# A graph layer and an attention layer on eight cores: values on four column quarters, row sums from ScalarE, and VectorE's work in another order

**Trace summary.** One profiled execution on the slowest core, in us unless ns is written; L12 is line 12 of the kernel. 1 busy time (PEld: TensorE's weight loads), 2 busy tenths in 40 slices (PEclk: granted clock), 3 DMA queues, 4 the chain that ended last, 5 costly groups with the idle time before them and its releaser, 6 DMA issues.

```text
span 330.6 us, 6476 instructions; the slowest of 8 cores (327.8 to 330.6 us)
## 1 busy us (share of the span) xinstructions
PE 294.4 (89%) x2488; PEld 259.0 (78%) x2488; DVE 250.1 (76%) x543; ACT 202.0 (61%) x298; POOL 83.9 (25%) x93
## 2 busy tenths in 40 slices
PE   0699849478999999999999999898999999999786
PEld 0589739478999999999999998565767677688576
DVE  1887799759999999999899567767777878733572
ACT  1145688717778887787888851236667576775150
POOL 5234899910000000000000000400997000000210
PEclk9999979979999999999999999979999999999999
DMA  6969916988233443422000000007000000000000
GB/s 111 257 96 189 241 66 199 294 101 274 91 97 123 145 145 127 145 65 96 17 18 2 0 2 1 0 2 254 2 2 1 2 3 2 0 2 3 0 2 32
DMA packets 14162, 26.52 MB, mean 80 GB/s; under 512 B 3762, under 2 KB 11826, under 8 KB 12082
## 3 DMA queue, kind: packets, MB, share of 16 engines
q1 hardware_dynamic: 14132, 26.11, 29.0%
HBM read 25.85 MB, written 0.26 MB: 79 GB/s over the span
## 4 chain that ended last, share of the span: by engine, by line
PE 64%; DVE 12%; POOL 8%; issue 5%; DMA 5%; ACT 4%; SPq 0%; DVEq 0%; ACTq 0%; POOLq 0%
PE pa L521 18%; PE pt L437 10%; PE pa L625 9%; PE pq L610 6%; PE pq L457 5%; PE pq L437 5%; PE pt L568 3%; DMA att<-in_L_gnn_attn 3%; ACT edge L793 2%; DMA bkr<-in_L_gnn_bk 2%; PE pt L556 2%; PE pt L722 2%; DVE edge_mask L927 2%; PE pa L731 2%; DVE ring L1027 2%
## 5 line engine op out<-in xcount | busy, mean ns | idle before, releaser
L521 PE MATMUL pa<-proj_a,weight_a 128*128 128x256 f32 x256 | 75.7, 296 | 2.7 <-issue 1.4
L521 PE MATMUL pa<-proj_b,weight_a 128*128 128x256 f32 x256 | 73.0, 285 | 0.0
L521 PE MATMUL pa<-proj_a,weight_b 128*128 128x256 f32 x256 | 73.0, 285 | 0.0
L521 PEld LDWEIGHTS pa<-proj_a,weight_a 128*128 128x128 f32 x256 | 49.6, 194 | 3.2 <-issue 1.6
L521 PEld LDWEIGHTS pa<-proj_b,weight_a 128*128 128x128 f32 x256 | 49.8, 195 | 0.0
L521 PEld LDWEIGHTS pa<-proj_a,weight_b 128*128 128x128 f32 x256 | 49.6, 194 | 0.0
L950 DVE TENSOR_TENSOR weight_b<-pq,weight_a 128x1024 fp32r<-128x1024 f32 x32 | 39.1, 1221 | 4.4 <-ACT weight_a L785 4.4
L395 POOL TENSOR_TENSOR brstd<-own_var,minus_half 128x1 f32<-128x1 f32 x16 | 8.8, 552 | 131.5 <-DVE own_var L980 131.5
L855 ACT ACTIVATE ring<-ring,least 128x1024 f32<-128x1024 f32 x32 | 37.1, 1159 | 8.2 <-DVE least L1027 8.2
L941 DVE CUSTOM_DVE_ANT_0 edge<-s_row,edge_mask 128x2048 f32<-128x2048 f32 x16 | 38.3, 2392 | 1.1 <-ACT s_row L745 1.0
L785 ACT CAST weight_a<-pq 128x1024 fp32r<-128x1024 f32 x32 | 32.5, 1017 | 9.8 <-PE pq L437 9.5
(11 more groups left out here) (166 smaller groups left out, 526.4 us busy)
## 6 DMA issues: line engine op xcount, KB each, us to landing
adj_in<-in_adj SPq DMA_DIRECT2D x16, 1024.0 KB, 6.2
x_in_rows<-in_x SPq DMA_DIRECT2D x4, 512.0 KB, 10.5
x_tile<-in_x SPq DMA_DIRECT2D x16, 128.0 KB, 2.4
w<-in_L_gnn_W SPq DMA_DIRECT2D x2, 1024.0 KB, 7.0
w<-in_L_gnn_W SPq DMA_DIRECT2D x1, 256.0 KB, 6.1
att<-in_L_gnn_attn SPq DMA_DIRECT2D x2, 128.0 KB, 8.2
target_rows<-in_L_gnn_h_target SPq DMA_DIRECT2D x1, 256.0 KB, 9.6
wk<-in_L_gnn_Wk SPq DMA_DIRECT2D x1, 256.0 KB, 4.5
```

The lines of the kernel that those rows point to most:

```text
L521: last = pe.matmul(pa[:, t % 2, 0:D], weights[:, h, k * P:(k + 1) * P], rows[:, j, :], start=(j == 0 and i == 0), stop=(j == NT - 1 and i ...
```

**Timings so far.**

- median of 3 runs: 332.2 us (331.31 to 332.33)
- profiled execution: 332.45 us, span of the slowest core 330.6 us (cores 327.8 to 330.6)
- busy in the span: PE 294.4 (89%), DVE 250.1 (76%), ACT 202.0 (61%), POOL 83.9 (25%)
- 30 to 210 us (180 us, graph stage): PE 164.85, DVE 153.43, ACT 128.54, POOL 44.87
- 270 to 280 us (10 us, attention): PE 10.00, DVE 7.22, ACT 6.53, POOL 0.00
- 290 to 300 us (10 us, no scores left): PE 10.00, DVE 3.16, ACT 7.88, POOL 0.00

**Reference program.**

```python
h = relu(layernorm(x))                                  # x: 2048 x 256
p = h @ W
e = where(adj > 0, leaky_relu(s1[:, None] + s2[None, :], 0.2), NEG)   # s1, s2: p times two vectors
x = x + elu(softmax(e) @ p)                             # graph layer
hs, ht = layernorm(relu(layernorm(x))) * g1 + b1, layernorm(h_target) * g1 + b1
q, k, v = ht @ Wq + bq, hs @ Wk + bk, hs @ Wv + bv      # 8 heads of 32
probs = softmax(where(adj != 0, q @ k.T / sqrt(32), NEG))
ht = layernorm(ht + (probs @ v) @ Wo + bo) * g2 + b2
out = x + ht + gelu(ht @ W1) @ W2                       # W1: 256 x 1024
```

**Patch.**

- The value tile loses its column of ones (33 columns become 32), and the value products go to four column quarters; `quarters` adds four results. The row sums now come from the exponential's accumulator on ScalarE, two halves per unit, added at the end by VectorE.
- The value bias is no longer a product. VectorE adds it as it copies the projected values out of PSUM, which ScalarE did before. GpSimd no longer builds `v_bias`, and splits one row of biases where it split two.
- VectorE copies chunk 3 between the third and the fourth minimum of the same step, and not at the start of the next one.
- ScalarE's copies of the context and of `unscaled` each move ahead of a copy of probabilities.
- Between the two stages, scores of round 3, head 0, go ahead of round 2, heads 2 and 3.

```diff
-    turned_a, turned_b = sb("turned_a", [P, 2, D], F32R, bias_only), ...
+    turned_a, turned_b = sb("turned_a", [P, D], F32R, bias_only), ...
...
-    for dst, pieces in ((k_bias, (turned_a[:, 0, :], turned_b[:, 0, :], bk_a[:], bk_b[:])), (v_bias, (turned_a[:, 1, :], turned_b[:, 1, :]))):
-        for r, piece in enumerate(pieces):
+    for r, piece in enumerate((turned_a, turned_b, bk_a, bk_b)):
...
 def project_values(p):
-    pe.matmul(to, nodes[:, (2 * p + k) * P:(2 * p + k + 1) * P], v_bias[:], start=True, stop=False)
...
 def weigh_values(u, c):
-    at = SECOND * (k % 2)
-    last = pe.matmul(pa[at:at + VW, u % 2, 0:P], value[:, c * BLK + k, u % HEADS, :], probs[:, c, k * P:(k + 1) * P],
-                     start=(c == 0 and k < 2), stop=(c == CH - 1 and k >= BLK - 2))
+    at = HD * k
+    last = pe.matmul(pa[at:at + HD, u % 2, 0:P], value[:, c * BLK + k, u % HEADS, :], probs[:, c, k * P:(k + 1) * P],
+                     start=(c == 0), stop=(c == CH - 1))
...
+score_heads(3, (0,), apart=True)
 score_heads(2, (2, 3), apart=True)
-score_heads(3, (0,), apart=True)
...
-    act.activation(here, here, ACT.Exp, bias=least[:, u % (2 * QUAD), QUAD - 1:QUAD], scale=-1.0).then_inc(C_probs, 1)
+    act.activation(here, here, ACT.Exp, bias=least[:, u % (2 * QUAD), QUAD - 1:QUAD], scale=-1.0,
+                   accum_out=sums[:, u, half:half + 1]).then_inc(C_probs, 1)
...
 for n in C_STEPS:                                   # ScalarE
     exponentiate(n, 0)
-    copy_even(n - 1, 2)
     # contextT copied
+    copy_even(n - 1, 2)
     exponentiate(n, 1)
-    copy_even(n, 0)
     # unscaled copied
+    copy_even(n, 0)
...
+def add_value_bias(p):                              # VectorE
+    dve.wait_ge(E_v, p + 1)
+    for k in range(2):
+        t = 2 * p + k
+        dve.scalar_tensor_tensor(out=value[:, t, :, 0:HD], in0=bias_rows[:, 1, :].rearrange("p (h d) -> p h d", d=HD), scalar=node[:, t:t + 1],
+                                 in1=pt[:, 1, k * D:(k + 1) * D].rearrange("p (h d) -> p h d", d=HD), op0=ALU.mult, op1=ALU.add).then_inc(E_value, 1)
...
     normalise(s - 1)
+    if s % 2 == 0:
+        add_value_bias((s - 4) // 2)
...
 for n in C_STEPS:                                   # VectorE
-    copy_odd(n - 1, 3)
     copy_odd(n, 1)
-    mask_and_least(n + LEAD_ROUNDS)
+    mask_and_least(n + LEAD_ROUNDS, (0, 1, 2))
+    copy_odd(n, 3)
+    mask_and_least(n + LEAD_ROUNDS, (3,))
```

More of the change, by code:

```diff
@@ L52 @@
 QSCALE = HD ** -0.5
-VW = HD + 1
-SECOND = 64
 XG = 4
@@ L66 @@
 POST = 9
-PAST_EARLY = 312
+PAST_EARLY = 362
 HALF = N // 2
@@ L78 @@
 EARLY_ROUNDS = 4
+DRAIN_ORDER = ((2, 0), (2, 1), (3, 0), (2, 2), (2, 3), (3, 1), (3, 2), (3, 3))
+DRAIN_PLACES = {at: 2 * QUAD + k + 1 for k, at in enumerate(DRAIN_ORDER)}
 def build(nc, x, adj, nodemask, W0, attn0, h_target, ln1_scale, ln1_bias, Wq, bq, Wk, bk, Wv, bv, Wo, bo,
@@ L116, in build @@
         early.close()
-        value = sb("value", [P, NT, HEADS, VW])
+        value = sb("value", [P, NT, HEADS, HD])
         queryT = sb("queryT", [P, KC, ROWS])
-        contextT = sb("contextT", [SECOND + VW, 2, P])
+        contextT = sb("contextT", [P, 2, P])
         context = sb("context", [P, TT, D])
         bias_only = ExitStack()
-        turned_a, turned_b = sb("turned_a", [P, 2, D], F32R, bias_only), sb("turned_b", [P, 2, D], F32R, bias_only)
+        turned_a, turned_b = sb("turned_a", [P, D], F32R, bias_only), sb("turned_b", [P, D], F32R, bias_only)
         bk_a, bk_b, bias_part = (sb(n, [P, D], F32R, bias_only) for n in ("bk_a", "bk_b", "bias_part"))
@@ L127, in build @@
         ln2s, ln2b, bor = (sb(n, [P, D]) for n in ("ln2s", "ln2b", "bor"))
-        unscaled = sb("unscaled", [P, TT, HEADS, VW])
-        halves = sb("halves", [P, VW])
+        unscaled = sb("unscaled", [P, TT, HEADS, HD])
+        halves, quarters = sb("halves", [P, 2 * HD]), sb("quarters", [P, HD])
+        sums, sum_all = sb("sums", [P, UNITS, 2]), sb("sum_all", [P, TT, HEADS])
         past_early = sb("past_early", [P, PAST_EARLY])
@@ L152, in build @@
         wk_a, wk_b, wv_a, wv_b = (sb(n, [P, KC, D], F32R, graph) for n in ("wk_a", "wk_b", "wv_a", "wv_b"))
-        k_bias, v_bias = sb("k_bias", [P, D], F32R, graph), sb("v_bias", [P, D], F32R, graph)
+        k_bias, bias_rows = sb("k_bias", [P, D], F32R, graph), sb("bias_rows", [P, 2, D], scope=graph)
         x_tile = sb("x_tile", [P, X_SLOTS, D], scope=graph)
@@ L210, in build @@
         LATE = 4 * 16
-        BIASED = 14
+        BIASED = 11
         def after(eng, s, value):
@@ L248, in wait_slot, with place @@
             after(eng, copied(c), u * 2 + c // 2)
+        def place(n, i):
+            return DRAIN_PLACES.get((n, i), n * QUAD + i + 1)
         def score_bank(i):
@@ L320, in _ @@
             sp.wait_ge(E_key, PAIRS)
-            sp.wait_ge(E_value, PAIRS)
+            sp.wait_ge(E_value, NT)
             sp.dma_start(w1[:], W1.rearrange("(c p) n -> p c n", p=P)).then_inc(ffn_in, 16)
@@ L363, in biases @@
                 pool.wait_ge(bias_in, 16)
-                pool.tensor_scalar(turned_a[:], joined[:], 1.0, None, ALU.mult).then_inc(bias_made, 1)
+                pool.tensor_scalar(turned_a[:], bias_rows[:, 0, :], 1.0, None, ALU.mult).then_inc(bias_made, 1)
                 pool.tensor_scalar(bk_a[:], bkr[:], 1.0, None, ALU.mult).then_inc(bias_made, 1)
                 pool.wait_ge(bias_made, 2)
-                pool.tensor_tensor(turned_b[:], joined[:], turned_a[:].bitcast(F32), ALU.subtract).then_inc(bias_made, 1)
+                pool.tensor_tensor(turned_b[:], bias_rows[:, 0, :], turned_a[:].bitcast(F32), ALU.subtract).then_inc(bias_made, 1)
                 pool.tensor_tensor(bk_b[:], bkr[:], bk_a[:].bitcast(F32), ALU.subtract).then_inc(bias_made, 1)
@@ L370, in biases @@
                 done = 4
-                for dst, pieces in ((k_bias, (turned_a[:, 0, :], turned_b[:, 0, :], bk_a[:], bk_b[:])), (v_bias, (turned_a[:, 1, :], turned_b[:, 1, :]))):
-                    for r, piece in enumerate(pieces):
-                        held = bias_part if r else dst
-                        pool.tensor_scalar(held[:], piece.bitcast(F32), ident[:, r:r + 1], None, ALU.mult).then_inc(bias_made, 1)
+                for r, piece in enumerate((turned_a, turned_b, bk_a, bk_b)):
+                    held = bias_part if r else k_bias
+                    pool.tensor_scalar(held[:], piece[:].bitcast(F32), ident[:, r:r + 1], None, ALU.mult).then_inc(bias_made, 1)
+                    done += 1
+                    pool.wait_ge(bias_made, done)
+                    if r:
+                        pool.tensor_tensor(k_bias[:], k_bias[:].bitcast(F32), bias_part[:].bitcast(F32), ALU.add).then_inc(bias_made, 1)
                         done += 1
                         pool.wait_ge(bias_made, done)
[L377 to L380, removed]
             queries()
@@ L389, in _ @@
             pool.wait_ge(A_proj, PAIRS)
-            pool.memset(value[:, :, :, HD:HD + 1], 1.0).then_inc(values_ready, 1)
-            pool.tensor_tensor(halves[:], ident[:, 0:VW], ident[:, SECOND:SECOND + VW], ALU.add).then_inc(values_ready, 1)
+            pool.tensor_tensor(halves[:], ident[:, 0:2 * HD], ident[:, 2 * HD:4 * HD], ALU.add).then_inc(values_ready, 1)
+            pool.wait_ge(values_ready, 1)
+            pool.tensor_tensor(quarters[:], halves[:, 0:HD], halves[:, HD:2 * HD], ALU.add).then_inc(values_ready, 1)
             for t in range(NT):
@@ L548, in project_keys @@
                         pe.wait_ge(Q_copied, 1)
-                    after(pe, E_value, p)
+                    after(pe, E_value, 2 * p)
                     for m in range(KC):
@@ L567, in project_values @@
                             for c in range(KC):
-                                last = pe.matmul(to, rows[:, c, here], weight[:, c, :], start=False, stop=(i == len(products) - 1 and c == KC - 1))
+                                last = pe.matmul(to, rows[:, c, here], weight[:, c, :], start=(i == 0 and c == 0), stop=(i == len(products) - 1 and c == KC - 1))
                     last.then_inc(E_v, 1)
@@ L582, in turn_probs @@
                         if u == 0 and c < 2:
-                            pe.wait_ge(E_value, PAIRS)
+                            pe.wait_ge(E_value, NT)
                         for k in range(BLK):
@@ L590, in turn_context @@
                     pe.wait_ge(C_contextT, u + 1)
-                    pe.matmul(pa[:, u % 2, P:P + VW], contextT[:, u % 2, :], halves[0:SECOND + VW, :], start=True, stop=True).then_inc(C_turned, 1)
+                    pe.matmul(pa[:, u % 2, P:P + HD], contextT[:, u % 2, :], quarters[:], start=True, stop=True).then_inc(C_turned, 1)
             def score_heads(n, heads, apart=False):
@@ L608, in score_heads @@
                         if apart:
-                            pe.wait_ge(C_least, (n - 1) * QUAD + i + 1)
+                            pe.wait_ge(C_least, place(n - 1, i))
```

(55 more changed lines are left out.)

**Effect.** The edit saved 3.6% of the run time.

The changed kernel takes 319.71 us (median of 4 runs, 318.92 to 321.82), against 332.06 us for the kernel before on the same chip (331.31 to 332.33). The ratio is 0.9641, with a 95% interval of 0.9593 to 0.969. The profiled execution took 318.92 us; its slowest core is now core 4, with a span of 317.1 us (cores 312.9 to 317.1). The span of a core varies with the clock it was granted, so stretches are compared between cores that ran them at full clock where that matters, and the ratios, unlike the medians of the runs further down, leave out slow runs, those in which some cores ran long at a lower clock.

A forecast was written before the change was run, and what follows sets the result against it. The prediction took TensorE to bound the kernel wherever the change acts. From 332.2 us it subtracted 8, 2.5 and 3.4 to reach 318.3, or 319 with some lost in handovers, between 313.5 and 325.

The forecast's parts named there:

- The value products fall to half: Attention: each group of eight value products falls from about 1.0 to 0.5 us if four overlap; TensorE needs about 4.3 us.
- VectorE then closes the loop, at 4.65 us a step: Attention, twelve steps with scores: scores, four minima and a copy set about 4.65 us, not 5.33; 8 us saved.
- Steps without scores go from 4.3 to 3.7 us: Attention's last four steps: from 4.3 us towards ScalarE's 3.7 us; with two half-steps behind them, another 2.5 us saved.
- 3.4 us at the start, from GpSimd's shorter chain of biases: Graph stage, start: GpSimd loses about 6 us of work, so VectorE's 3.42 us wait for brstd goes; 3.4 us saved.
- The rest of the graph stage is even: Graph stage after its start: TensorE loses 1.9 us, VectorE gains 7 us of additions; counted even, one microsecond either way.
- Slower, if the quarters did not overlap: Attention stays as it was, additions delay each tile's weights by 7 us against 3.4 gained: 336 us; slower 0.03.

**Why the prediction was right.**

The forecast was 319 us, between 313.5 and 325, and 319.71 came out. The main cause is the one it named: in attention, TensorE takes the value products four at a time, and VectorE copies a chunk of probabilities between its third and fourth minimum instead of behind four of them. From the first to the last value product the kernel needs 67.5 us where it needed 79.3, 11.8 of the 12.35 us by which the median fell. Both parts are needed for that. With the value products put back on two column places alone this stretch took 77.9 us and the kernel 330.27, against 331.52 for the kernel before; with VectorE's copies put back ahead of the minima alone the stretch took 73.6 us and the kernel 328.53.

- **The value products fall to half.** Said: each group of eight from 1.0 to 0.5 us, if four overlap as four scores do. Measured: 0.58 us, and 1.00 us again on two places. The Trainium skill, page "TensorEngine Tiling (Array Packing)", section "Theoretical Speedup", gives a factor of up to 2 for a dimension of at most 64 and up to 4 for at most 32; from two places to four the trace shows 1.00 / 0.58 = 1.7.
- **VectorE then closes the loop, at 4.65 us a step.** Said: the next scores wait for four minima with a copy among them. Measured: 4.66 us on average over ten steps and 4.59 in a typical one, with TensorE waiting 0.25 us for the fourth minimum before the scores. With the copy behind the minima the typical step took 5.18 us, because TensorE's next transposition waited for that copy. The same page of the Trainium skill, section "PSUM Bottleneck", warns that once TensorE is faster, copying out of PSUM may become the limit; that run agrees, with TensorE waiting 0.47 us for the copy in such a step.
- **Steps without scores go from 4.3 to 3.7 us.** Too little, and with the wrong engine as the limit: they went from 4.27 to 3.42. The forecast held ScalarE to be the limit at 3.7. But TensorE is still busy without a gap there, and the step is shorter by twice what a group of products lost (2 x 0.42 or 0.43 us). ScalarE keeps pace at 3.45 us, read-outs included: an exponential is shown with 1.15 us, but its read-out starts 1.05 us after it began. From one round of scores to the next, ten steps gave 6.7 of the 11.8 us (5.34 to 4.66 each); from the last round of scores on it was 4.6, where 2.5 were forecast for the end of the loop; 0.5 came ahead of them.
- **3.4 us at the start, from GpSimd's shorter chain of biases.** This is the step that failed. The wait of 3.42 us was read from the slowest core, and only that one of the eight had it: there GpSimd turned to the first inverse deviation 5.0 us after VectorE had begun its variance, on the other seven 0.8 us after, while VectorE had other work. From the variance to the normalised tile the change saves 3.5 us on that core (5.89 to 2.35) and 0.4 us on the seven (2.7 to 2.35). Without that wait the next cores, with spans of 329.3 us against 330.6, would have set the time. With the old way of the bias put back alone, VectorE waited 0.34 to 0.35 us on every core.
- **The rest of the graph stage is even.** Also off, the other way. From the first normalised tile to the first scores it is 133.8 us on all eight cores, where seven needed 135.0 to 135.2 and one 133.7. VectorE's 16 additions, shown with 0.47 us each, are waited for by nobody there; at the hand-over to attention they cost 0.5 us. That the 1.3 us are TensorE's bias products is not shown: with the bias as a product again, five cores took 134.9 to 135.1 us and three 133.5 to 133.6. Start, graph stage and hand-over together are worth some 2 us: that kernel took 321.89 us, and its interval overlaps the changed kernel's.
- **The sum came out because the errors cancel**, so that it met the time within a microsecond is luck: attention gave 11.8 us where 10.5 were forecast; the bias gave about 2 where 3.4 were.
- **Slower, if the quarters did not overlap** (336 us was the price): they do overlap, and the additions did not delay the tiles.

ScalarE's new order plays a small part at most: with the old order put back alone the stretch of the value products took 67.9 us instead of 67.5, and the kernel 320.86 us, with an interval that overlaps the changed kernel's. What stays open is some 2.2 us of the run with VectorE's old order, which lie outside the attention loop, where its cores were granted a lower clock.

**What to carry to other kernels.**

When the bounding engine gets faster, work out the next loop through the other engines before counting the saving, and do so for each kind of step: here, in the steps with scores, the faster products with the old order of copies left a step of 5.18 us, the new order without them one of 5.33, and both together 4.59, while in the steps without scores TensorE remained the limit and the whole saving came through. Look at a wait on every core before putting it into the sum, since the profile's page shows the slowest core, which may be slowest because of just that wait. Build a step of an engine from the starts of consecutive instructions, not from their shown durations.

**What the runs showed of the hardware that was not expected.**

The read-out of ScalarE's accumulator is shown with 0.19 to 0.23 us behind each exponential, but the next operation starts 0.09 to 0.10 us after it began: 1.14 us after the start of the exponential (281.74 to 282.88), where it was 1.05 before (263.34 to 264.39). So sums for 32 exponentials cost ScalarE some 3 us in all, an estimate from 32 x 0.09 to 0.10, most of it in steps where it had time to spare. And 32 columns take as long as 33: on two column places a group of eight value products took 1.00 us with the ones column (before) and without it.
